# Expert-pick expansion by pairs of 64-partition products, and a second expert matrix split by TensorE and ScalarE

**Profiler page.** The page is one execution under the profiler, slowest core; times in us unless marked ns, Lnnn a source line. Parts: engine busy times, 40 slices in busy tenths (PEclk is TensorE's granted clock), DMA queues, the critical chain, the costliest instruction groups (busy, mean ns, idle before and its releaser), DMA issues.

```text
span 1210.0 us, 30564 instructions
## 1 busy us (share of the span) xinstructions
PE 1109.4 (92%) x11848; PEld 921.5 (76%) x11848; DVE 1050.9 (87%) x3880; ACT 842.8 (70%) x1664; POOL 4.5 (0%) x20
## 2 busy tenths in 40 slices
PE   4363599999999999999999999999999999998998
PEld 3242378888888888888888888888888888887886
DVE  1899989899898989899898989899898989899822
ACT  2264377777777777777777777777777767776765
POOL 1000000000000000000000000000000000000000
PEclk9776799999999999999999999999999999999999
DMA  9200000000000000000000000000001000000000
GB/s 344 95 1 18 1 19 2 19 11 11 18 2 28 2 28 2 19 11 20 10 2 27 2 27 2 19 10 19 11 1 28 2 19 2 10 2 11 2 11 9
DMA packets 18704, 26.46 MB, mean 22 GB/s; under 512 B 1280, under 2 KB 17536, under 8 KB 17536
## 3 DMA queue, kind: packets, MB, share of 16 engines
q1 hardware_dynamic: 18560, 24.52, 6.1%
HBM read 20.32 MB, written 4.19 MB: 20 GB/s over the span
## 4 chain that ended last, share of the span: by engine, by line
PE 66%; DVE 20%; ACT 7%; issue 6%; POOL 0%; DVEq 0%; ACTq 0%; POOLq 0%
PE bank L1040 21%; PE bank L1022 12%; PE bank L1072 9%; PE bank L1024 6%; PE bank L1153 6%; PE bank L1046 3%; DVE hot_a L823 3%; DVE hot_b L832 2%; PE bank L1110 2%; PE bank L1117 2%; PE bank L1137 2%; DVE top_at L729 2%; ACT bank L434 2%; PE bank L1091 1%; ACT L499 1%
## 5 line engine op out<-in xcount | busy, mean ns | idle before, releaser
L1040 PE MATMUL bank<-z,down_t 128*128 128x256 f16 x3072 | 378.9, 273 | 8.5 <-ACT w_lo L424 8.5
L1022 PE MATMUL bank<-up,w_hi 128*128 128x256 f16 x2048 | 349.2, 273 | 1.8 <-DVEq L866 1.8
L1040 PEld LDWEIGHTS bank<-z,down_t 128*128 128x128 f16 x3072 | 292.5, 98 | 65.4 <-ACT w_lo L424 20.5
L434 ACT ACTIVATE bank<-bank,gelu_scale 128x256 f32<-128x256 f32 x512 | 208.1, 444 | 174.1 <-PE bank L1040 171.8
L1024 PE MATMUL bank<-up,w_lo 128*128 128x256 f16 x1024 | 279.1, 273 | 0.0
L846 DVE TENSOR_TENSOR bank<-bank,s_all 128x512 f32<-128x512 f32 x256 | 177.4, 693 | 86.9 <-ACT bank L434 81.4
L1022 PEld LDWEIGHTS bank<-up,w_hi 128*128 128x128 f16 x2048 | 199.7, 98 | 49.5 <-issue 2.1
L476 ACT ACTIVATE s_all<-bank,s_scale 128x512 f32<-128x512 f32 x256 | 162.1, 684 | 82.2 <-PE bank L1072 81.2
L417 ACT ACTIVATE w_hi<-bank 128x512 f16<-128x512 f32 x256 | 155.1, 606 | 31.5 <-DVE bank L846 31.0
L1072 PE MATMUL bank<-hot_b,hot_a 128*128 128x64 f16 x4096 | 143.5, 194 | 27.1 <-DVE hot_b L832 24.9
L1072 PEld LDWEIGHTS bank<-hot_b,hot_a 128*128 128x128 f16 x4096 | 138.2, 99 | 36.6 <-DVE hot_b L832 34.1
(11 more groups left out here) (124 smaller groups left out, 1005.8 us busy)
## 6 DMA issues: line engine op xcount, KB each, us to landing
x_in<-in_x SPq DMA_DIRECT2D x16, 256.0 KB, 2.8
q_t<-in_ctx SPq DMA_DIRECT2D x16, 256.0 KB, 2.9
s_all<-in_L_ffn_expert_down SPq DMA_DIRECT2D x4, 1024.0 KB, 12.1
s_all<-in_L_ffn_expert_up SPq DMA_DIRECT2D x4, 1024.0 KB, 19.9
out_dram<-x SPq DMA_DIRECT2D x16, 256.0 KB, 2.2
up<-in_L_ffn_w_q SPq DMA_DIRECT2D x1, 2048.0 KB, 11.1
up<-in_L_ffn_keys SPq DMA_DIRECT2D x2, 256.0 KB, 6.1
up<-in_L_xattn_w_q SPq DMA_DIRECT2D x1, 256.0 KB, 3.0
```

The lines of the kernel that those rows point to most:

```text
L434: g = nc.scalar.activation(tile, tile, ACT.Gelu, scale=gelu_scale[:, 2 * k + e : 2 * k + e + 1])
L1022: mm(acc[t], w_hi[:, (n - UP_LAG) % WBUF, e, cols], up[:, 2 * j + e, part, :], start=(j == 0 and e == 0 and t == 0 and part == 0), stop=Fa ...
L1040: h = mm(h_ps[n % HBUF][:, e * NTOK : (e + 1) * NTOK], down_t[:, gp, a, j * P : (j + 1) * P], z16[:, (it + 1) % 3, zp, a, :], start=(e == ...
```

**Timings so far.**

| | us |
|---|---|
| median of 3 runs | 1213.31 |
| lowest and highest | 1211.32 and 1216.95 |
| the profiled execution | 1211.85 |
| its span in the trace | 1210.0 |
| TensorE matmul busy (92% of the span) | 1109.4 |
| VectorE busy (87%) | 1050.9 |
| ScalarE busy (70%) | 842.8 |
| granted TensorE clock, mean | 0.971 |

**Task.**

```python
def _L0_ffn_ref(x, w_q, keys, expert_down, expert_up, norm_w):
    xn = _rmsnorm(x, norm_w)
    q = (xn @ w_q.T).reshape(b, t, H, 2, DK)               # H = 8, DK = 128
    sim1 = jnp.einsum('bthd,hkd->bthk', q[..., 0, :], keys[:, :, 0, :])   # 64 keys each
    sim2 = jnp.einsum('bthd,hkd->bthk', q[..., 1, :], keys[:, :, 1, :])
    s1, i1 = jax.lax.top_k(sim1, K)                        # K = 8
    s2, i2 = jax.lax.top_k(sim2, K)
    all_sc = (s1[..., :, None] + s2[..., None, :]).reshape(b, t, H, K * K)
    fs, pk = jax.lax.top_k(all_sc, K)
    fi = jnp.take_along_axis(all_idx, pk, axis=-1)         # all_idx = i1 * 64 + i2
    hidden = jax.nn.gelu(jnp.einsum('btd,bthkd->bthk', xn, expert_down[fi]), approximate=False)
    hidden = hidden * jax.nn.relu(fs)
    return jnp.einsum('bthk,bthkd->btd', hidden, expert_up[fi])
x = x + _L0_xattn_ref(_layernorm(x), ctx, ctx, w_q, w_k, w_v, 1)
x = x + _L0_ffn_ref(_layernorm(x), ...)
```

**Change tried.**

1. The pick expansion. `hot_b` loses its zero blocks: per partition and n it has 32 columns for each part in place of 64, and `weights_t` and the multiply on VectorE halve with it. TensorE makes, for each n and each part, two products over 64 partitions with 32 columns (one for either half of the batch, into different banks) in place of one over 128 partitions with 64 columns. The first one-hots of a batch are made in slot 6 in place of slot 7.
2. The split of `expert_up` in iteration 1: TensorE multiplies the float32 matrix by a scaled identity into a bank, ScalarE stores that as float16 (high part), TensorE subtracts the high part from the bank, ScalarE stores the rest (low part). Before, ScalarE scaled from SBUF and VectorE made the low part.
3. The norm's weights as a column come from a TensorE transpose of the broadcast row, not from a strided DMA; the order of the first loads changes.

```diff
--- before.py
+++ after.py
@@ -51,18 +51,16 @@
     NSIM = 2 * NHEAD * NKEY
     BANK = 512
     GT = 16
-    HG = GT // 2
     NG = P // GT
     SLOTS = NPAIR
     TURN_AT = 5
     S_AT = (8, 9, 10, 11, 12, 13, 14, 15)
     NCHUNK = 4
     UP_LAG = 3
-    UP_AT = {3: (0, 1), 4: (2, 3), 6: (4, 5), 7: (6, 7)}
+    UP_FROM = 5
     TURNED = 6
     LOW_DOWN = {(0, 13): 0, (0, 14): 1, (0, 15): 2, (1, 0): 3, (1, 1): 4, (1, 2): 5, (1, 3): 6, (1, 4): 7}
-    LOW_UP = {5: (0, 1, 2, 3), 8: (4, 5), 9: (6, 7)}
-    HOT_AT = (7, 8, 9, 10, 11, 12, 13, 14)
+    HOT_AT = (6, 8, 9, 10, 11, 12, 13, 14)
     HBUF = 3
     LOW_LAG = 2
     WBUF = 4
@@ -136,11 +134,11 @@
         wexp = sb("wexp", [P, NT])
         winv = sb("winv", [P, NT])
         codes_t = sb("codes_t", [P, 2, P, 2], F16)
-        weights_t = sb("weights_t", [P, P, 2, NT, 2], F16)
+        weights_t = sb("weights_t", [P, P, 2, 2], F16)
         token_scale = sb("token_scale", [P, 3, NT])
         hot_a = sb("hot_a", [P, 2, GT, P], F16)
 
-        hot_b = sb("hot_b", [P, 2, GT, 2, NT * NE], F16)
+        hot_b = sb("hot_b", [P, 2, GT, 2, NE], F16)
         hot_j = sb("hot_j", [P, GT, NE], F16)
 
         work = hot_a[:, 0].rearrange("p c t -> p (c t)")
@@ -167,6 +165,7 @@
         attn_in = spare[:, 6144:7168].rearrange("p (w a d) -> p w a d", w=2, a=ND)
         attn_t = spare[:, 7168:8192].rearrange("p (w a d) -> p w a d", w=2, a=ND)
         norm_row = w_hi[:, 0].rearrange("p e t -> p (e t)").bitcast(F32)
+        ident_up = w_hi[:, 1].rearrange("p e t -> p (e t)").bitcast(F32)[:, 0:P]
         keys_raw = sims[:]
         setup_room = w_lo[:, 1, :, :].rearrange("p e t -> p (e t)").bitcast(F32)
         norm_col, up_max, all_max = (setup_room[:, 2 * i : 2 * i + 2] for i in range(3))
@@ -192,6 +191,7 @@
         wv_loaded = sem("wv_loaded")
         keys_loaded = sem("keys_loaded")
         norm_loaded = sem("norm_loaded")
+        norm_turned = sem("norm_turned")
         down_loaded = [sem(f"down_loaded{i}") for i in range(NCHUNK)]
         up_loaded = [sem(f"up_loaded{i}") for i in range(NCHUNK)]
         consts = sem("consts")
@@ -218,7 +218,9 @@
         experts_max_ready = sem("experts_max_ready")
         experts_max_shared = sem("experts_max_shared")
         scales_ready = sem("scales_ready")
+        up_copied = sem("up_copied")
         up_hi_ready = sem("up_hi_ready")
+        up_left = sem("up_left")
         up_lo_ready = sem("up_lo_ready")
         setup_pool = sem("setup_pool")
         setup_dve = sem("setup_dve")
@@ -315,6 +317,13 @@
         def flat(t):
             return t.rearrange("p a d -> p (a d)")
 
+        def pairs_at(k):
+
+            return [u for u in (2 * (k - UP_FROM), 2 * (k - UP_FROM) + 1) if 0 <= u < NPAIR]
+
+        def pair_bank(u):
+            return bank[u % 4][:].rearrange("p (e d) -> p e d", d=D)
+
         def chunk(i):
             return slice(i * NE // NCHUNK, (i + 1) * NE // NCHUNK)
 
@@ -338,15 +347,13 @@
             weight(attn_in[:, 1], halves(attn_wk), attn_loaded)
             sp.dma_start(x_in[:, 0], x[0].rearrange("(t p) d -> p t d", p=P)).then_inc(x_loaded[0], 16)
             sp.dma_start(ctx_in[:], ctx[0].rearrange("(t p) d -> p t d", p=P)).then_inc(ctx_loaded, 16)
-            load_x(1)
             weight(wv[:], halves(attn_wv), wv_loaded)
+            weight(norm_row, norm_w.partition_broadcast(P), norm_loaded)
             kv = ffn_keys.rearrange("(g h) k s c -> (h k) s g c", h=2)
             for s in range(2):
                 weight(keys_in[:, s], kv[:, s], keys_loaded)
             weight(ffn_wq_in, ffn_wq.rearrange("(g p) d -> p g d", p=P), keys_loaded)
-            sp.dma_start(norm_col, norm_w.rearrange("(a p) -> p a", p=P),
-                         allow_slow_non_contiguous=True).then_inc(keys_loaded, 16)
-            weight(norm_row, norm_w.partition_broadcast(P), norm_loaded)
+            load_x(1)
             for w, src, semaphores in ((down_in, expert_down, down_loaded), (up_in, expert_up, up_loaded)):
                 for i in range(NCHUNK):
                     weight(w[:, chunk(i)], src.rearrange("(p j) d -> p j d", j=NE)[:, chunk(i)], semaphores[i])
@@ -380,7 +387,6 @@
             st.add(nc.gpsimd.memset(minus16[:], 0.0))
             st.add(nc.gpsimd.memset(causal[:], 0.0))
             st.add(nc.gpsimd.memset(ident_bf[:], 0.0))
-            st.add(nc.gpsimd.memset(weights_t[:].rearrange("p c q t e -> p (c q t e)"), 0.0))
             st.add(nc.gpsimd.iota(col[:], [[1, P]], base=0, channel_multiplier=0,
                                   allow_small_or_imprecise_dtypes=True))
             st.add(nc.gpsimd.iota(ranks[:], [[1, K], [0, 2]], base=0, channel_multiplier=0,
@@ -458,12 +464,10 @@
                             nc.scalar.activation(
                                 codes_t[:].rearrange("p q t e -> p (q t) e"),
                                 turned[:, 0 : 2 * P].unsqueeze(2).to_broadcast([P, 2 * P, 2]), ACT.Copy)
-                            for t in range(NT):
-                                rows = slice(t * NPICK, (t + 1) * NPICK)
-                                w = nc.scalar.activation(
-                                    weights_t[rows, :, :, t, :],
-                                    turned[rows, 2 * P : 4 * P].rearrange("p (q t) -> p t q", q=2).unsqueeze(
-                                        3).to_broadcast([NPICK, P, 2, 2]), ACT.Copy)
+                            w = nc.scalar.activation(
+                                weights_t[:],
+                                turned[:, 2 * P : 4 * P].rearrange("p (q t) -> p t q", q=2).unsqueeze(
+                                    3).to_broadcast([P, P, 2, 2]), ACT.Copy)
                             w.then_inc(picks_t_ready, 1)
                         if k in S_AT:
                             g = S_AT.index(k)
@@ -471,11 +475,10 @@
                                 after(act, w_ready, (b - 1) * NPAIR)
                             act.wait_ge(s_filled, b * NG + g + 1)
                             tiles = s_all[:, (it + 1) % 2].rearrange("p j (t n) -> p t j n", t=NT)
-                            for half in range(2):
-                                at = g * GT + half * HG
+                            for t in range(NT):
                                 s = nc.scalar.activation(
-                                    tiles[:, :, :, at : at + HG],
-                                    s_ps[half][:].rearrange("p (n t j) -> p t j n", t=NT, n=HG), ACT.Copy,
+                                    tiles[:, t, :, g * GT : (g + 1) * GT],
+                                    s_ps[t][:].rearrange("p (n j) -> p j n", n=GT), ACT.Copy,
                                     scale=s_scale[:, 0:1])
                             s.then_inc(s_stored, 1)
                     if "front" in stages:
@@ -502,6 +505,9 @@
                             copy(flat(v[:]), f_ps[1][:])
                             if isinstance(it, int) and it == 0:
                                 act.wait_ge(keys_turned, 1)
+                                nc.scalar.activation(
+                                    norm_col, bank[3][:, 0 : ND * P].rearrange("p (a t) -> p a t", t=P)[:, :, 0],
+                                    ACT.Copy).then_inc(norm_turned, 1)
                                 for s in range(2):
                                     nc.scalar.activation(keys_t[:, s], bank[4 + s][:], ACT.Copy).then_inc(keys_t_ready, 1)
                         if k == 4:
@@ -536,12 +542,15 @@
                         high_down(k + 5)
                     if lagged(stages, k, 1) and k < S_AT[0]:
                         high_part(n - 1)
-                    if it == 1 and k in UP_AT:
-                        for i in UP_AT[k]:
-                            tiles = slice(i * NE // NG, (i + 1) * NE // NG)
-                            act.wait_ge(scales_ready, 1)
-                            nc.scalar.activation(up[:, tiles, 0, :], up_in[:, tiles], ACT.Copy,
-                                                 scale=up_scale).then_inc(up_hi_ready, 1)
+                    if it == 1:
+                        for u in pairs_at(k):
+                            act.wait_ge(up_copied, u + 1)
+                            nc.scalar.activation(up[:, 2 * u : 2 * u + 2, 0, :], pair_bank(u),
+                                                 ACT.Copy).then_inc(up_hi_ready, 1)
+                        for u in pairs_at(k - 1):
+                            act.wait_ge(up_left, u + 1)
+                            nc.scalar.activation(up[:, 2 * u : 2 * u + 2, 1, :], pair_bank(u),
+                                                 ACT.Copy).then_inc(up_lo_ready, 1)
 
             def scale_down(q):
 
@@ -578,13 +587,6 @@
             def inverse(o, i, steps):
 
                 steps.link(ts(o.bitcast(I32), i.bitcast(I32), -1.0, ONE_OVER, ALU.mult, ALU.add))
-
-            def low_up(i):
-
-                tiles = slice(i * NE // NG, (i + 1) * NE // NG)
-                dve.wait_ge(up_hi_ready, i + 1)
```

(51 more changed lines are left out.)

**Outcome.** The kernel now needs 0.87% less time.

The changed kernel takes 1203.52 us (median of 5 runs, 1203.13 to 1207.22) against 1213.31 us (5 runs, 1211.32 to 1217.32) of the kernel before, measured beside it: a ratio of 0.9913, 95% interval 0.9889 to 0.9937. The profiled execution has a span of 1201.7 us (before 1210.0).

The account below looks back on a forecast made before the run. The prediction took TensorE to bound the steady part and VectorE iteration 1: 1213 - 35 (steady waits) - 12 (iteration 1) + 10 (narrower products) = 1176 us, range 1150 to 1255; faster 0.57, within 0.5% 0.08, slower 0.35.

Parts of the forecast that it names:

- 3 us or so: Steady part: TensorE waits for ScalarE and VectorE each iteration; relieving VectorE recovers most over 14 dense iterations, about 35 us.
- 64.5 us a batch: Steady part: estimate of TensorE's own work in an iteration of about 67.7 us.
- VectorE's relief itself: The multiply that makes hot_b is halved: 156.8 us of VectorE should become about 80, 5 us less each iteration.
- Iteration 1: VectorE is the limit there; losing low parts (9.8 us) and 5 us of hot_b gains 12 us, less the new split.
- The price on TensorE: Product groups of the pick expansion: 64 narrow products stay near 1.0 us a group; 128 groups cost about 10 us more.
- The mechanism named: In a product group, a product over one half of the partitions overlaps the next over the other, keeping it near 1.0 us.
- each product keeps taking about 29 ns: Rival: groups take 1.86 us, 119 us more against 47 gained, about 1280 us (1240 at 20 ns); slower given 0.35.

**Why the prediction was wrong in its size.**

**Main cause.** In the kernel before, TensorE and VectorE had chains of work and waits of almost equal length in a steady batch of 67.65 us (from one batch to the next, once the dense products run). With VectorE relieved and the products left as they were, a batch took 67.35 us; with TensorE's products of the expansion halved and VectorE left as it was, 67.53 us; with both relieved, 64.72 us. The change relieves VectorE alone, so in the steady part there were 0.30 us to gain a batch, and the new form of the products takes 0.57 us of TensorE. The steady part therefore got 0.26 us a batch slower (67.92 us), 3.4 us in all, and the whole gain, 10.2 us before the dense products begin and 1.5 us in the iteration of the last picks, is made once. So the kernel went from 1213.31 to 1203.52 us, where 1176 us was forecast.

**The step that failed: "3 us or so" of every batch as time in which TensorE waits, most of it given back by the relief of VectorE (about 35 us).** TensorE's own work was estimated at 64.5 us a batch. Taking each matmul of one batch of the kernel before at the median distance to the next start of its own line gives 66.0 us, so 1.7 us were waits. The prediction doesn't list the terms of its 64.5 us, so which of them was too short stays open; the attention's float32 products and transposes alone take 7.8 us of it. And of the 1.7 us only some 0.3 us were VectorE's to give: the one step of a steady batch at which TensorE waits for `hot_b`, into the first group. In the timeline of the kernel before it takes 0.39 us in place of the usual 0.11:

```profile
590.34 0.27 PE L1024 MATMUL bank<-up,w_lo 128*128 128x256 f16 x1
...
590.73 1.11 PE L1072 MATMUL bank<-hot_b,hot_a 128*128 128x64 f16 x32
```

With VectorE relieved and the products left as they were this wait is gone, and the batch is 0.30 us shorter. That is 4 us over the steady part where about 35 us was forecast.

Most of the other waits in the kernel before end with a store of ScalarE: two steps of TensorE near the turn of the batch are 0.78 and 0.23 us longer than usual. There the chain goes through ScalarE, which loads its function table twice, for the softmax and back for the GELU. ScalarE in the changed kernel:

```profile
630.79 1.28 ACT L502 ACT_TABLE_LOAD   x1
...
633.99 1.28 ACT L440 ACT_TABLE_LOAD   x1
```

and what TensorE then waits for, also in the changed kernel (in brackets: idle before, and its releaser):

```profile
636.67 1.48 PE L1057 MATMUL bank<-z,down_t 128*128 128x256 f16 x12 [0.61 <-ACT w_lo L430]
```

In the kernel before the same wait is there, and the change doesn't touch it:

```profile
645.03 1.49 PE L1040 MATMUL bank<-z,down_t 128*128 128x256 f16 x12 [0.61 <-ACT w_lo L424]
```

That the two loads cause this wait is read from the order of these rows; no run takes them out. VectorE's 20% of the chain of waits in the kernel before was not time to be won, as another chain of nearly the same length lay beside it. VectorE's relief itself was a little under what was forecast: the `hot_b` multiply went from 1225 to 692 ns, 88.5 us in all where about 80 was expected, 4.2 us less a batch and not 5.

**Iteration 1 (the one before the dense products begin), forecast at 12 us less the cost of the new split: right in kind, 10 us in size.** From the first store of z, the normed rows that the dense products read, to the first low-part subtraction of the dense products it was 99.6 us before and 89.7 us after, 9.9 us less. VectorE was busy for 29.61 of 30 us there (120 to 150 us), and lost the low parts of the up matrix (9.8 us) and part of the `hot_b` multiply. With the split of the up matrix, the norm column and the order of the loads alone 7.1 us were gained, with the pick expansion alone 4.4 us; these runs don't separate the split from the other two. In the changed kernel, making the first one-hots of a batch a slot later again costs 3.3 us there. The new split costs TensorE 15.3 us of float32 products and 4.8 us of subtractions in busy time, but TensorE had been busy for only 16.9 of 30 us. The granted clock of that stretch also rose, from 0.78 to 0.94; it is not needed for the expansion's share, as with the pick expansion alone it was 0.73.

**The price on TensorE, forecast at about 1.0 us a group and 10 us in all: right in size, but it lies elsewhere.** The 64 products themselves became no longer than the 32 before: from the first to the last start 0.79 us in place of 0.90. The price is the border between full-height and half-height products, 0.1 us more on the way in and about 0.08 us more on the way out, which the prediction didn't name. It makes a group 0.06 us longer, and a batch 0.57 us with the products right behind the groups, about 9 us over 16 batches. The mechanism named, overlap of products over different halves of the partitions, is shown: with all products of one half first and then those of the other, the kernel took 1296.15 us, 1.0664 of the kernel before.

**The rival, "each product keeps taking about 29 ns", 1280 us:** it describes that reordered kernel, with 25 ns a product in place of 29, and not the change, which takes turns between the halves. Its sums don't quite come out: 1213 + 119 - 47 is 1285 us, and at 20 ns a product a group takes 1.28 us, 45 us more in all, which gives 1211 us and not 1240.

**The sum again, with measured terms:** 10.2 us at the start and 1.5 us near the end gained, 3.4 us lost in the steady part, 8.3 us of span (1210.0 to 1201.7). The prediction had 47 us gained and 10 us lost.

**What to carry to other kernels.**

Before pricing the relief of an engine, add up the other engine's own work from start distances over one whole period: the period less that sum bounds what the relief can win; here it was 1.7 us a batch, and 0.30 us of it came from 4.2 us of relief. Look at where an engine's idle time lies before taking it as a share of every period: 25.5 of the 27.1 us that TensorE waited before its product groups lay in the first batch. If two engines' chains are nearly equal, expect almost nothing from either relief alone; the second one made can bring nearly all of itself, as here (3.2 us a batch). Cut both before judging either. When a product is broken over parts of the partitions, let neighbours take turns between the parts, and count about 0.1 us at each border to full-height products.

**What the runs showed of the hardware that was not expected.**

- Products over 64 partitions with 32 columns start 25 ns apart within one half of the partitions. When the halves take turns, a product of the other half starts 3 to 4 ns behind each, so two start in 25 ns (0.79 us for 64 starts, and 1.51 us when the halves don't take turns). The 32 products over 128 partitions with 64 columns start 29 ns apart.
- TensorE has two speeds at the start of the program. The same eight float32 products of the first batch took 2.01 us in the profiled execution of the changed kernel and 3.79 us in that of the kernel with the split of the up matrix alone, in the chain of waits:

```profile
21.87 2.01 PE bank L1129 x8
```

```profile
23.29 3.79 PE bank L1136 x8
```

  The first entry of full clock in the record of the granted clock is at 19.0 us in the first and at 32.5 us in the second; nearly twice the time fits 1.2 GHz in place of 2.4 GHz. The first store of z comes at 60.27 us in the first and at 65.75 us in the second. In four of the other traces full clock starts at 19 to 21 us and z is stored at 60.1 to 61.7 us, in the other three at 29 to 34 us and at 64.8 to 66.4 us. This fits the two values near which the changed kernel's executions lie, 1203.1 to 1204.3 and 1207.2 us, but one trace of each kernel doesn't show that it makes them: with the first one-hots made a slot later the profiled execution was of the early kind (z at 60.68 us) and took 1207.32 us, and another took 1204.03. What decides when full clock is first granted, these runs don't show.
